# Row scores in two visits per step in place of three, the fifth unit beside the weighted sums

**Profiler page.** How to read it: one execution, slowest core, us unless ns; L and a number is a source line. 1 busy time by engine, 2 the same in 40 slices (tenths; PEclk the granted TensorE clock), 3 DMA queues, 4 the chain that set the end, 5 groups by cost and what they waited for, 6 DMA issues and landing times.

```text
span 307.6 us, 8451 instructions
## 1 busy us (share of the span) xinstructions
PE 296.9 (97%) x3547; PEld 134.6 (44%) x3547; DVE 199.1 (65%) x395; ACT 177.4 (58%) x300; POOL 102.6 (33%) x143
## 2 busy tenths in 40 slices
PE   7899999989999999979999999999999999999994
PEld 2555444435544444524444444444444444444431
DVE  4894992676456656655878787876876878731124
ACT  1638958865543333456666686657765686556410
POOL 5120011769444444432323243224422243223120
PEclk9999999999999999978999999999999999999999
DMA  7960003457100000001122211222112220100003
GB/s 253 380 231 3 1 0 85 135 163 216 36 0 2 2 1 4 0 5 43 48 57 75 72 29 55 65 75 68 39 41 72 71 60 18 39 5 36 36 34 136
DMA packets 20711, 20.71 MB, mean 67 GB/s; under 512 B 6080, under 2 KB 17088, under 8 KB 20672
## 3 DMA queue, kind: packets, MB, share of 16 engines
q1 hardware_dynamic: 19808, 19.60, 20.6%
q10 hardware_dynamic: 864, 0.56, 0.6%
HBM read 15.69 MB, written 4.46 MB: 65 GB/s over the span
## 4 chain that ended last, share of the span: by engine, by line
PE 83%; ACT 6%; DVE 5%; issue 3%; DMA 1%; POOL 0%; POOLq 0%; SPq 0%; DVEq 0%
PE ps L929 19%; PE ps L958 12%; PE ps L1019 12%; PE ps L1030 11%; PE ps L856 9%; PE ps L1046 7%; PE ps L991 6%; PE ps L983 3%; ACT mgu L570 1%; DMA x_sb<-x 1%; ACT early L570 1%; PE ps L848 1%; DVE hid L720 1%; DVE gated L714 1%; PE ps L944 1%
## 5 line engine op out<-in xcount | busy, mean ns | idle before, releaser
L747 DVE TENSOR_REDUCE negm<-ps 128x2 f32<-128x512 f32 (+7 forms) x128 | 88.9, 743 | 14.6 <-PE ps L991 14.6
L929 PE MATMUL ps<-xhl,mgu 128*128 128x512 f16 (+1 forms) x352 | 78.4, 379 | 0.8 <-DVE hid L720 0.8
L570 ACT ACTIVATE early<-ps,escale 128x512 f32<-128x512 f32 x80 | 52.9, 686 | 28.8 <-PE ps L1019 28.7
L570 ACT ACTIVATE mgu<-ps,escale 128x512 f32<-128x512 f32 x80 | 53.2, 687 | 28.1 <-PE ps L1019 28.0
L1019 PE MATMUL ps<-raw,kstack 66*128 66x512 f16 x160 | 61.0, 389 | 1.7 <-ACT early L570 0.7
L958 PE MATMUL ps<-mdT,hbuf 128*128 128x512 f16 (+1 forms) x176 | 53.2, 387 | 0.0
L929 PEld LDWEIGHTS ps<-xhl,mgu 128*128 128x128 f16 (+1 forms) x352 | 34.1, 100 | 40.5 <-issue 1.5
L393 POOL TENSOR_SCALAR_AFFINE_SELECT mgu<-mgu 128x512 f32<-128x512 f32 x32 | 20.3, 634 | 56.1 <-ACT mgu L570 55.9
L393 POOL TENSOR_SCALAR_AFFINE_SELECT early<-early 128x512 f32<-128x512 f32 x32 | 20.3, 634 | 55.2 <-ACT early L570 55.0
L373 POOL TENSOR_TENSOR hbuf<-hid,hbuf 128x512 f16<-128x512 f32 (+1 forms) x22 | 25.7, 1168 | 36.0 <-ACT hbuf L527 36.0
L714 DVE SCALAR_TENSOR_TENSOR gated<-ps,sig 128x512 f32<-128x512 f32 (+1 forms) x22 | 15.2, 690 | 29.7 <-ACT sig L520 29.7
(11 more groups left out here) (110 smaller groups left out, 274.4 us busy)
## 6 DMA issues: line engine op xcount, KB each, us to landing
raw<-q_parts SPq DMA_DIRECT2D x128, 64.0 KB, 2.3
q_parts<-hbuf SPq DMA_DIRECT2D x8, 256.0 KB, 2.5
out<-x_sb SPq DMA_DIRECT2D x8, 256.0 KB, 2.0
early<-wqT SPq DMA_DIRECT2D x1, 1024.0 KB, 7.7
x_sb<-x SPq DMA_DIRECT2D x2, 512.0 KB, 11.9
wo_sb<-woT SPq DMA_DIRECT2D x1, 1024.0 KB, 15.5
raw<-wg SPq DMA_DIRECT2D x1, 680.0 KB, 9.1
raw<-wu SPq DMA_DIRECT2D x1, 680.0 KB, 10.4
```

The source lines that it names most:

```text
L570: nc.scalar.activation(dst, ps[:, 4 + s % 2, :].rearrange("p (h q) -> p h q", h=GH), ACT.Exp, scale=escale[:, 0:1]).then_inc(exp_ready, 1)
L747: last = nc.vector.tensor_reduce(negm[:, g % 2, 2 * a:2 * a + 2], ps[:, bank:bank + 2, col:col + keys], axis=AX.X, op=ALU.max, negate=True)
L929: last = nc.tensor.matmul(ps[0:rows, bank, :], w[:, c, m * P:m * P + rows], xh[:, c, t], start=c == 0 and h == 0, stop=c == DC - 1 and h == 1)
```

**Starting point.**

| | before |
|---|---|
| time, median of 3 runs | 308.46 us (308.07 to 309.65) |
| the profiled execution | 309.35 us, span 307.6 us |
| PE (TensorE) busy | 296.9 us, 97% |
| DVE (VectorE) busy | 199.1 us, 65% |
| ACT (ScalarE) busy | 177.4 us, 58% |
| POOL (GpSimd) busy | 102.6 us, 33% |
| maxima L747 on DVE | 128 instructions, 88.9 us |
| row scores L991 and their masks L983 on PE | 1024 each, 28.2 and 19.7 us |
| down products L958 on PE | 176, 53.2 us |
| weighted sums L1030 on PE | 512, 37.9 us |

**Reference program.**

```python
xn = _layernorm(x)
q = (xn @ wq_w.T + wq_b).reshape(b, t, 32, 16)
k1, v1 = (xn @ wk_w.T + wk_b), (xn @ wv_w.T + wv_b)
scores = jnp.einsum('bqhd,bkd->bhqk', q, k1) / jnp.sqrt(16.)
weights = jax.nn.softmax(jnp.where(causal, scores, -jnp.inf))
attn = jnp.einsum('bhqk,bkd->bqhd', weights, v1).reshape(b, t, 512)
h = silu(oct_ternary_linear(xn, w_gate)) * oct_ternary_linear(xn, w_up)
x + attn @ wo_w.T + wo_b + oct_ternary_linear(h, w_down)
```

**Change tried.** The five units of row scores are cut anew: four pairs of banks with 8 blocks of keys each, and a lone one (block pair 3) that lays both its halves side by side in bank 6, the bank of the weighted sums. They are made in two visits, at places 3 and 7. In the first two groups, made during the hidden values, three visits stay, and the lone unit is in bank 4. The down products move to the eight other places of a step (none in place 5 of every third step), the additions that empty their bank move in VectorE's order, and the output products go to places 4, 6 and 8.

```diff
--- before.py
+++ after.py
@@ -47,39 +47,41 @@
 
 QB = 32
 NQ = T // QB
-UNITS = [(0, ((3, 0), (2, 8 * QB))), (0, ((4, 0), (1, 10 * QB))), (2, ((6, 0), (0, 14 * QB))), (0, ((7, 0),)), (2, ((5, 0),))]
+UNITS = [(0, ((7, 0),)), (2, ((6, 0), (0, 14 * QB))), (0, ((5, 0), (1, 12 * QB))), (2, ((4, 0), (2, 10 * QB))), (6, ((3, 0),))]
 NU = len(UNITS)
-FREE = [-1, 1, 0, 2, 3]
-VISITS = [(0,), (1, 2), (3, 4)]
+LONE = NU - 1
+FREE = [-2, -1, 1, 2]
+VISITS = [(0, 1), (2, 3, 4)]
+EARLY_VISITS = [(0, 1), (2, 3), (4,)]
 TURN_BANKS = [7] + [4] * (NG - 1)
-VISIT_AT = [{2: 0, 4: 1, 7: 2}] + [{0: 0, 3: 1, 6: 2}] * (NG - 1)
+VISIT_AT = [{3: 0, 7: 1}] * NG
 
 
 
 DOWN_BANK = 7
 EARLY = 2
 MDT_AT = {6: (0, 3), 7: (3, 6), 8: (6, 9), 9: (9, MF)}
-ROWS_AT = {10 + 2 * (len(VISITS) * g + v): (g, v) for g in range(EARLY) for v in range(len(VISITS))}
-MAXIMA_EARLY = {17: 0}
+ROWS_AT = {10 + 2 * (len(EARLY_VISITS) * g + v): (g, v) for g in range(EARLY) for v in range(len(EARLY_VISITS))}
+MAXIMA_EARLY = {15: 0}
 BY_ACT = ((3,), (2, 3), (2, 3))
 BUILT = [sum(DC - len(by) for by in BY_ACT[:w]) for w in range(4)]
 BUILT_ACT = [sum(len(by) for by in BY_ACT[:w]) for w in range(4)]
 DOWN_FIRST = (0, 2)
 EXPANDED_AT = {2: (1, 3, 0), 3: (1, 3, 1)}
-EVEN_AT = [(0, 4), (0, 5), (0, 7), (0, 8), (0, 9), (1, 0), (1, 1), (1, 2), (1, 4), (1, 5), (1, 5)]
-ODD_AT = [(1, 7), (1, 8), (1, 9), (2, 1), (2, 2), (2, 4), (2, 5), (2, 7), (2, 8), (2, 9), (3, 1)]
+EVEN_AT = [(0, 1), (0, 2), (0, 4), (0, 5), (0, 6), (0, 8), (0, 9), (1, 0), (1, 1), (1, 2), (1, 4)]
+ODD_AT = [(1, 6), (1, 8), (1, 9), (2, 0), (2, 1), (2, 2), (2, 4), (2, 5), (2, 6), (2, 8), (2, 9)]
 DOWN_AT = {}
 for j in range(NT // 2):
     for odd, places in enumerate((EVEN_AT, ODD_AT)):
         for m, (step, s) in enumerate(places):
             DOWN_AT.setdefault((3 * j + step, s), []).append((2 * j + odd, m))
 DOWN_STEPS = 3 * NT // 2
-DOWN_ADDED = {3 * j + a: (2 * j + b - 1, n) for j in range(NT // 2) for a, b, n in ((1, 1, 2), (3, 2, 0))}
+DOWN_ADDED = {3 * j + a: (2 * j + b - 1, n) for j in range(NT // 2) for a, b, n in ((1, 1, 0), (2, 2, 1))}
 MAXIMA_AT = 3
 SUMS_AT = 3
 SUMS_BANK = 6
 OUT_BANK = 7
-OUT_AT = {k: [(s, k - DOWN_STEPS, c) for c, s in enumerate((4, 7, 9) if k < NG - 2 else (4, 6, 8)) if k - DOWN_STEPS < TT]
+OUT_AT = {k: [(s, k - DOWN_STEPS, c) for c, s in enumerate((4, 6, 8) if k < NG - 2 else (4, 6, 8)) if k - DOWN_STEPS < TT]
              + [(1, k - DOWN_STEPS - 1, DC - 1) for _ in range(k > DOWN_STEPS)] for k in range(DOWN_STEPS, NG + 1)}
 LATE_AT = {NG - 2: [(2, 4, 0), (5, 5, 0), (7, 6, 0), (9, 7, 0)],
            NG - 1: [(0, 4, 1), (2, 5, 1), (5, 6, 1), (7, 7, 1)],
@@ -741,11 +743,14 @@
             def maxima(g, n):
                 dve.wait_ge(rows_ready, NU * g + n + 1)
                 first, blocks = UNITS[n]
-                bank = 4 * (g < EARLY) + first
+                bank = (4 + first % 6) if g < EARLY else first
                 for a, col in blocks:
                     keys = 2 * QB * (a + 1)
-                    last = nc.vector.tensor_reduce(negm[:, g % 2, 2 * a:2 * a + 2], ps[:, bank:bank + 2, col:col + keys],
-                                                   axis=AX.X, op=ALU.max, negate=True)
+                    if n == LONE:
+                        src = ps[:, bank, 0:2 * keys].rearrange("p (o c) -> p o c", o=2)
+                    else:
+                        src = ps[:, bank:bank + 2, col:col + keys]
+                    last = nc.vector.tensor_reduce(negm[:, g % 2, 2 * a:2 * a + 2], src, axis=AX.X, op=ALU.max, negate=True)
                 last.then_inc(rows_used, 1)
 
             def split_maxima(g):
@@ -793,9 +798,9 @@
                             copy_down(a)
                     if B * m + b in ROWS_AT:
                         g, v = ROWS_AT[B * m + b]
-                        for n in VISITS[v]:
+                        for n in EARLY_VISITS[v]:
                             maxima(g, n)
-                        if v == len(VISITS) - 1:
+                        if v == len(EARLY_VISITS) - 1:
                             split_maxima(g)
                     if B * m + b in MAXIMA_EARLY:
                         copy_maxima(MAXIMA_EARLY[B * m + b])
@@ -806,25 +811,24 @@
             dve.wait_ge(xhi_ready, B * DC)
             for k in range(NG + 1):
                 rows, down_added = k + EARLY < NG, DOWN_ADDED.get(k)
-                if rows:
-                    maxima(k + EARLY, 0)
-                if down_added and down_added[1] == 0:
-                    add_down(down_added[0])
                 if k > DOWN_STEPS:
                     add_output(k - DOWN_STEPS - 1)
                 if k + 1 < NG:
                     copy_maxima(k + 1)
                 if rows:
+                    maxima(k + EARLY, 0)
                     maxima(k + EARLY, 1)
-                    maxima(k + EARLY, 2)
                 if k:
                     turn_sums(k - 1)
+                if down_added and down_added[1] == 0:
+                    add_down(down_added[0])
+                if rows:
+                    maxima(k + EARLY, 2)
+                    maxima(k + EARLY, 3)
                 if down_added and down_added[1]:
                     add_down(down_added[0])
                 if rows:
-                    maxima(k + EARLY, 3)
-                    maxima(k + EARLY, 4)
-                if rows:
+                    maxima(k + EARLY, LONE)
                     split_maxima(k + EARLY)
                 if k and k % 2 == 0:
                     turn_means(k // 2 - 1)
@@ -969,26 +973,38 @@
                     pe.wait_ge(hid_ready, 2 * MF)
                 if n == 0:
                     pe.wait_ge(stack_ld[g % 2], 16 * COPIES * len(PAIRS) * (g // 2 + 1))
-                if NU * g + FREE[n] > 0:
+                if n == LONE and g < EARLY:
+                    pe.wait_ge(rows_used, NU * g + 3)
+                elif n == LONE and g > EARLY:
+                    pe.wait_ge(turned_ready, g - EARLY)
+                elif n == 0 and g == 1:
+                    pe.wait_ge(rows_used, NU)
+                elif n < LONE and NU * g + FREE[n] > 0:
                     pe.wait_ge(rows_used, NU * g + FREE[n])
-                if g == 1 and n == 2:
+                if g == 1 and n == 1:
                     pe.wait_ge(mt_read, 1)
                 first, blocks = UNITS[n]
-                bank = 4 * (g < EARLY) + first
+                bank = (4 + first % 6) if g < EARLY else first
+                lone = n == LONE
                 for a, col in blocks:
                     end = col + 2 * QB * (a + 1)
                     for h in range(GH):
                         for odd in range(2):
-                            half_rows = slice(odd * BANDS, (odd + 1) * BANDS)
-                            nc.tensor.matmul(ps[h * QB:(h + 1) * QB, bank + odd, end - (2 - odd) * QB:end], pick[half_rows, :],
-                                             maskq[half_rows, 0:(2 - odd) * QB], start=col == 0, stop=False, skip_group_check=True)
+                            tile = 0 if lone else odd
+                            half_rows = slice(tile * BANDS, (tile + 1) * BANDS)
+                            right = end + (odd * end if lone else 0)
+                            nc.tensor.matmul(ps[h * QB:(h + 1) * QB, bank + tile, right - (2 - odd) * QB:right], pick[half_rows, :],
+                                             maskq[half_rows, 0:(2 - odd) * QB], start=col == 0 and not (lone and odd), stop=False,
+                                             skip_group_check=True)
                 for a, col in blocks:
                     for h in range(GH):
                         for odd in range(2):
-                            half_rows = slice(odd * BANDS, (odd + 1) * BANDS)
+                            tile = 0 if lone else odd
+                            half_rows = slice(tile * BANDS, (tile + 1) * BANDS)
+                            left = odd * 2 * QB * (a + 1) if lone else col
                             keys = QB * (2 * a + odd + 1)
                             at_q = (g % SLOTS) * GW + h * T + keys - QB
-                            last = nc.tensor.matmul(ps[h * QB:(h + 1) * QB, bank + odd, col:col + keys],
+                            last = nc.tensor.matmul(ps[h * QB:(h + 1) * QB, bank + tile, left:left + keys],
                                                     qstack[half_rows, at_q:at_q + QB],
                                                     kpairs[half_rows, (g // GB) * T:(g // GB) * T + keys],
                                                     start=False, stop=True, skip_group_check=True)
@@ -1024,6 +1040,8 @@
                 pe.wait_ge(sel_ready, len(DIAG) * (g + 1))
                 if g:
                     pe.wait_ge(turned_ready, g)
+                if g + EARLY < NG:
+                    pe.wait_ge(rows_used, NU * (g + EARLY + 1))
                 for kc in range(TT):
                     for h in range(GH):
                         at = START[kc] + h * WIDTH[kc]
```

**After the run.** New time over old: 1.035, so slower.

The change makes the kernel slower: 318.94 us (median of 4 executions, 317.52 to 320.26) where the kernel before took 308.28 us; the ratio is 1.035, 95% interval 1.031 to 1.039. The profiled execution took 317.52 us, with a span of 315.8 us where before had 307.6 us.

A forecast was written before the change was run, and what follows sets the result against it. TensorE was taken as nearly full, with ScalarE's exponentials almost without slack. 308.5 - 0.5 + 2.4 + 1.2 + 1.0 + 0.8 = 313.4 us, lowered to 312.3 us for overlapping waits; range 307.3 to 315.5 us.

The forecast's parts named there:

- deduction of 1.1 us: Taken off the summed 313.4 us, giving 312.3 us: some waits would fall into time the exponentials need anyway.
- the first step: Down products start at place 1, but the last low half of the hidden values comes at 134.08 us: about 1 us lost.
- The down bank is emptied late: At tile changes the freeing addition stands behind maxima: 2.4 us for places 4 to 6, 1.2 us for 9 to 1.
- The steps with output products: Two steps put output products at places 4, 6 and 8 around the long visit: 0.4 us each, 0.8 us lost.
- No gain from the dropped visit in the steady steps: Steady steps: ScalarE has almost no slack, so dropping one of three visits gains nothing per step, -0.5 us in total.
- The way to the other side: Additions in time, even down pairs and the dropped visit give 0.2 us per step: 305.8 us; faster by over 0.5%: 0.14.

**Why the prediction was right in its direction and too small.**

The main cause of the slowdown is the wait for the one bank of the down products at each of the seven changes of token tile. VectorE's addition, which empties the bank, comes too late behind two units of maxima. With that wait taken away the changed kernel fell from 318.9 to 314.1 us, and ten steady steps from 102.9 to 98.8 us; the kernel before has 98.0 us there and gains nothing by the same edit. (A step is the work for one group of four heads, in ten places, each with one block of column scores; row scores, weighted sums and down products stand at fixed places between them.) With the down products put back in their old places these waits are gone too, but the ten steps still take 102.1 us: ScalarE then stands 1.0 us behind the long visit of row scores at place 7, in place of 0.64 us.

I forecast 312.3 us in a range up to 315.5 us; 318.9 us was measured. The steps that failed are the deduction of 1.1 us from the waits, the size of the first step (1.0 us forecast, some 2 us at equal clock measured, and more low clock besides) and a wait of the weighted sums that stood in the sum at nothing without a reason (1.1 us). Point by point:

- *The down bank is emptied late* (forecast 2.4 us for four changes between places 4 and 6, 1.2 us for three between places 9 and 1). The mechanism is the measured one. The size was 4.1 us or more: with the wait taken away the steps with the first kind became 0.50 us shorter (10.34 to 9.84 us), those with the second 0.69 us (10.54 to 9.85 us). Forecast were 0.6 and 0.4 us.
- *The deduction of 1.1 us, because some of these waits would fall into time the exponentials need anyway*. This step failed. ScalarE's time gives nothing back: each wait delays the scores behind it, and ScalarE stands too (0.40 us behind a wait of 0.33 us).
- *The first step, forecast 1.0 us*. This term was mis-sized most. With only the first step's down products moved behind place 3 the kernel took 314.9 us, 4.0 us less by the medians and 1.9 to 2.3 us less between executions at the same mean clock (0.995). I had counted the work that could not be done during TensorE's stand of 3.1 us, but not its clock. It was granted 0.70 from 134 to 136 us of the profiled execution and 0.50 from 136 to 138 us, and in none of four executions was the mean clock of the changed kernel 1.00, where before had it in 11 of 26. Of the twelve executions of the three kernels with this first step one had 1.00, so the stand makes the low clock likelier and not certain. At equal clock the step costs about 2.0 us, still twice the forecast. The Trainium skill, "TensorE: Matmul & The Clock Gate", Part 1, has the clock follow how busy TensorE has been; the trace agrees, 1.00 before the stand of 3.1 us and 0.50 after it.
- *The steps with output products, forecast 0.8 us*. They lost 0.77 and 1.01 us against before. Moving the third product from place 8 to place 9, away from the long visit, and dropping the added wait gave 0.6 us of each back, 0.1 us of it by the wait (dropped alone, it gave 0.11 and 0.10 us). So 0.5 us of each go with the place, by subtraction; the move was not run alone. Bunching is the likely reason, and the size was too small.
- *The added wait of the weighted sums*, not in the forecast at all. Without it the kernel took 1.1 us less at equal clock. The maxima it waits for were done over 1 us earlier (their split into parts began at 186.21 us, the sums at 187.95 us), so what it costs is its handling. The Trainium skill, "Perfetto Trace Analysis", Identifying Dependency Chains, says that an instruction that waits for several engines may have wait instructions put ahead of it; the trace fits this with 0.11 us more between the transpose and the sums in most steps (0.18 against 0.07 us), but no run shows the inserted instruction itself.
- *No gain from the dropped visit in the steady steps* (forecast -0.5 us in all). Right in kind: with four costs taken away (no wait for the bank, none of the sums for the maxima, the first step's down products later, the third output product at place 9) three steady steps with 22 pairs of down products took 29.36 us against 29.34 us before. The reason fits as well. The steps of eight down pairs do get shorter (9.89 against 9.96 us), but those of seven stay at 9.73 to 9.79 us, where the loss of one pair (0.43 us) should bring them to 9.46 us. ScalarE sets the pace there: in a step of 9.79 us its ten exponentials take 6.46 us, and its two stands (2.69 us behind the sums, 0.64 us behind the long visit) are the rest. No run made these stands shorter, so this reading rests on the trace.

Put together at full clock: 4.2 us for the changes of tile, 2.0 us for the first step, 1.1 us for the wait and 1.0 us for the place of the output products make 8.3 us of the estimated 9.0 us (8.8 to 9.3); with all four taken away at once 0.7 us were left over the kernel before (307.6 against 306.9 us). The 10.7 us between the medians hold some 1.7 us of lower clock besides. The remaining 0.7 us lie in the three steps behind the ten steady ones, which take 30.15 us against 29.32 us before; why they do stays open.

The way to the other side that I had named (additions in time, 0.2 us a step, 305.8 us) did not appear even where no addition was waited for.

**What to carry to other kernels.**

When work moves to other places of a fixed order, follow each shared buffer across its change of owner: how long the emptying engine's queue is at that moment, and how many places the producer has until it wants the buffer back. A visit between two tiles looks like overhead, but it can be the time in which the bank is emptied; removing it turns its cost into a wait. Even spreading helps only if the engine that follows (here the exponentials) has slack, and an early start helps only if the last input has come.

**What the runs showed of the hardware.**

- The length of the half-clock stretch behind one stand differs from run to run of one program: the changed kernel's four executions fell into two pairs 2.5 us apart (mean clock 0.995 and 0.984), thirteen of the kernel before into three groups 1.2 to 1.3 us apart (1.00, 0.994 and 0.989), and thirteen more into two (1.00 and 0.994, 1.5 us apart).
- A wait of the weighted sums whose value had been reached over 1 us earlier cost 1.1 us over 13 steps: with it the sums began 0.18 us after the transpose ahead of them in most steps, without it 0.07 us. Where TensorE stood for VectorE later in the step, dropping it gained nothing (10.34 us with and without).
- VectorE's scaled addition of 128x512 took 0.67 to 0.75 us with one operand in PSUM, whether GpSimd was at work or not. With both operands the same row of SBUF it took 0.73 to 0.74 us while GpSimd was idle. Beside a GpSimd instruction either the addition took 1.00 to 1.13 us, or it took 0.67 us and the GpSimd instruction 1.14 us in place of 0.64 us.
